# A group's later routing and scatters moved into the next group's steps, and a PSUM eviction moved to ScalarE

### Which function is being tuned?

```python
def ffn_ref(hidden, ...):
    h = rmsnorm(hidden, attn_norm_w)
    q, k, v = h @ q_w.T, h @ k_w.T, h @ v_w.T        # 16, 4 and 4 heads of 128
    q, k = rope(rmsnorm(q, q_norm_w)), rope(rmsnorm(k, k_norm_w))
    attn = softmax(causal(q k^T * scale)) v
    hidden = hidden + attn @ o_w.T
    tok = rmsnorm(hidden, ffn_norm_w)
    probs = softmax(tok @ gate_w.T)                  # 8 experts
    topv, topi = top_k(probs, 2)
    combine = topv / (sum(topv) + 1e-9) at topi
    moe = sum over experts of combine * ((silu(tok wg^T) * (tok wu^T)) wd^T)
    return hidden + moe
```

### What was edited?

For the first two groups routed, part 3 of the routing goes from step 14 to step 1 of the next group, the ranks from step 15 to step 2, and `place_rows` from steps 15 and 0 to steps 2 and 3. The third group's stay in steps 14 and 15. The eight scatters, one to a step in steps 1 to 8, stand in steps 4 to 8 with 1, 2, 2, 2 and 1 to a step. The two PSUM tiles of turned rows for the router are copied to SBUF by ScalarE in step 10, behind its squares, and no longer by VectorE; in the last group, behind the attention, VectorE still does it.

```diff
@@ -656,8 +656,9 @@
                         pool.wait_ge(w_hi4, E + t + 1)
                         nc.gpsimd.tensor_tensor(w3_lo[1][:, t], w3_raw[1][:, t], w3_hi[1][:, t].bitcast(F32),
                                                 ALU.subtract).then_inc(w_lo4p, 1)
-                if s.g >= 2 and 1 <= s.u <= 8:
-                    send(s.g - 2, s.u - 1)
+                if s.g >= 2 and 4 <= s.u <= 8:
+                    for j in ((0,), (1, 2), (3, 4), (5, 6), (7,))[s.u - 4]:
+                        send(s.g - 2, j)
                 if s.u == 4 * GB:
                     for j in range(3):
                         send(NG - 2, j)
@@ -890,6 +891,10 @@
                     if s.had(1):
                         act.wait_ge(g_ss, n)
                     nc.scalar.activation(sq[:], bank[0][:], ACT.Square, scale=SCALE).then_inc(g_sq, 1)
+                if s.u == 10 and not s.first:
+                    for k in range(KD):
+                        act.wait_ge(n_tp, 2 * (3 * NG + s.g - 1) + k + 1)
+                        nc.scalar.activation(h_t[:, k], bank[1 + k][:], ACT.Copy).then_inc(n_ev, 1)
                 if s.u == 12 and not s.first:
                     router_exp(s.g - 1)
                 if s.live(5):
@@ -1583,22 +1588,22 @@
                         if s.g >= 2:
                             dve.wait_ge(d_send[0], 16 * 2 * GB * (s.g - 1))
                         norm_rows(prev, done)
-                if s.u == 10:
+                if s.u == 10 and s.first:
                     for k in range(KD):
-                        if s.first:
-                            norm_weight(prev, done, k, 0, bank[1 + k])
-                        else:
-                            rows_turned(prev, done, k, bank[1 + k])
+                        norm_weight(prev, done, k, 0, bank[1 + k])
                 if s.u == 11 and not s.first:
                     routing_part(s.g - 1, 0, bank[2])
-                if 12 <= s.u <= 14 and not s.first:
+                if s.u in (12, 13) and not s.first:
                     routing_part(s.g - 1, s.u - 11)
-                if s.u == 15 and not s.first:
+                if s.u == 14 and s.g == NG - 1:
+                    routing_part(s.g - 1, 3)
+                if s.u == 15 and s.g == NG - 1:
                     place_rows(s.g - 1, 0)
-                    if s.g == NG - 1:
-                        place_rows(s.g - 1, 1)
-                if s.u == 0 and s.g >= 2:
-                    place_rows(s.g - 2, 1)
+                    place_rows(s.g - 1, 1)
+                if s.u == 1 and s.g >= 2:
+                    routing_part(s.g - 2, 3)
+                if s.u in (2, 3) and s.g >= 2:
+                    place_rows(s.g - 2, s.u - 2)
                 if s.u == 4 * GB:
                     first_tiles(0)
                 if s.u == 4 * GB + 2:
@@ -1988,7 +1993,7 @@
                         pe.wait_ge(g_vl, s.seq)
                     if s.u == 12 and not s.first:
                         pe.wait_ge(t_v0, 2 * s.g)
-                    if s.u == 0 and s.g >= 2:
+                    if s.u == 4 and s.g >= 2:
                         pe.wait_ge(s_v, GS * (s.g - 2) + 1)
                     token_product(bank[2][:], s.b, wkv_hi, wkv_lo, slice(HKV * DH, 2 * HKV * DH)).then_inc(g_vp, 1)
 
@@ -2076,7 +2081,10 @@
                 if s.u == 11 and not s.first:
                     pe.wait_ge(t_lt, s.g)
                     router_transposes(s.g - 1, bank[2])
-                if s.u == 15 and not s.first:
+                if s.u == 2 and s.g >= 2:
+                    pe.wait_ge(g_vl, GB * s.g + 1)
+                    ranks(s.g - 2, bank[2])
+                if s.u == 15 and s.g == NG - 1:
                     pe.wait_ge(g_vl, GB * (s.g + 1))
                     ranks(s.g - 1, bank[2])
```

### Where does the old version spend its time?

The page is one execution under the profiler, slowest core; times in us unless marked ns, Lnnn a source line. Parts: engine busy times, 40 slices in busy tenths (PEclk is TensorE's granted clock), DMA queues, the critical chain, the costliest instruction groups (busy, mean ns, idle before and its releaser), DMA issues.

```text
span 1276.2 us, 23086 instructions
## 1 busy us (share of the span) xinstructions
PE 1164.4 (91%) x7808; PEld 1045.7 (82%) x7808; DVE 780.1 (61%) x1639; ACT 655.5 (51%) x1866; POOL 507.2 (40%) x581
## 2 busy tenths in 40 slices
PE   6999999999999999899978999999999997688834
PEld 5888999999999999788867888888878886677833
DVE  3666454345434543566668878888888887564415
ACT  3554544444444444545546666666656655444412
POOL 4111311131113111433266666658856866313242
PEclk9999999999999999999989999999999999798957
DMA  9100000000000020220110860000001002244434
GB/s 337 50 1 2 18 1 17 1 1 1 18 1 1 1 84 1 99 100 18 31 53 1 275 213 2 1 1 18 17 2 55 22 5 51 71 133 138 144 92 132
DMA packets 50101, 70.43 MB, mean 55 GB/s; under 512 B 4555, under 2 KB 44235, under 8 KB 49003
## 3 DMA queue, kind: packets, MB, share of 16 engines
q1 hardware_dynamic: 46915, 60.56, 14.3%
q0 software_dynamic: 3072, 8.39, 2.1%
HBM read 41.12 MB, written 27.82 MB: 54 GB/s over the span
## 4 chain that ended last, share of the span: by engine, by line
PE 65%; DVE 9%; ACT 6%; issue 4%; POOL 4%; DMA 2%; another core or an unknown queue 2%; POOLq 0%; SPq 0%; ACTq 0%; DVEq 0%
PE bank L1735 11%; PE bank L1772 9%; PE bank L1923 7%; PE bank L1803 6%; PE bank L1980 5%; PE bank L1763 4%; PE bank L2113 4%; PE bank L1745 4%; PE bank L2072 2%; ACT p L878 2%; PE bank L2144 2%; PE bank L2007 2%; PE bank L1753 2%; PE bank L1864 2%
## 5 line engine op out<-in xcount | busy, mean ns | idle before, releaser
L553 POOL TENSOR_TENSOR p<-p,rinv 128x512 f32<-128x512 f32 x64 | 66.7, 1042 | 409.2 <-DVE rinv L1316 409.2
L878 ACT ACTIVATE p<-bank,nb,rq 128x128 f32<-128x128 f32 x256 | 113.9, 454 | 132.2 <-DVE nb L1529 132.2
L747 ACT ACTIVATE p<-bank,nmax 128x128 f32<-128x128 f32 x256 | 90.7, 367 | 117.1 <-DVE nmax L1304 117.1
L625 POOL TENSOR_TENSOR qr<-qr,rb 128x512 f32<-128x512 f32 x64 | 81.7, 1277 | 94.1 <-DVE rb L1490 93.4
L1735 PE MATMUL bank<-cur_hi,wqk_hi 128*128 128x512 f32 x256 | 108.7, 425 | 3.4 <-DVE cur_lo L1257 3.4
L1312 DVE COPY pt<-bank 128x512 f32<-128x512 f32 x64 | 44.2, 690 | 107.2 <-PE bank L1753 104.4
L1735 PE MATMUL bank<-cur_hi,wqk_lo 128*128 128x512 f32 x256 | 101.5, 397 | 0.0
L1735 PE MATMUL bank<-cur_lo,wqk_hi 128*128 128x512 f32 x256 | 101.3, 396 | 0.0
L756 ACT ACTIVATE o_hi<-bank,bqkv 128x512 fp32r<-128x512 f32 x64 | 44.2, 691 | 100.3 <-PE bank L1763 100.0
L1320 DVE SCALAR_TENSOR_TENSOR o_lo<-bank,bqkv,o_hi 128x512 fp32r<-128x512 f32 x64 | 48.0, 750 | 52.8 <-ACT o_hi L756 52.8
L1980 PE MATMUL bank<-wo_hi,o_hi 128*128 128x256 f32 x256 | 75.2, 294 | 3.9 <-DVE o_lo L1566 3.8
(11 more groups left out here) (259 smaller groups left out, 3869.9 us busy)
## 6 DMA issues: line engine op xcount, KB each, us to landing
token_scratch<-zeros SPq DMA_DIRECT2D x1, 13184.0 KB, 41.4
xs<-token_scratch SPq DMA_DIRECT2D x46, 128.0 KB, 2.1
wqk_raw<-in_wqk SPq DMA_DIRECT2D x8, 512.0 KB, 10.1
gate<-gates_scratch SPq DMA_DIRECT2D x8, 512.0 KB, 3.8
token_scratch<-eo SPq DMA_DIRECT2D x31, 128.0 KB
w_raw<-in_w SPq DMA_DIRECT2D x2, 1408.0 KB, 6.1
xres<-in_x SPq DMA_DIRECT2D x4, 512.0 KB, 9.0
wv_raw<-in_wv SPq DMA_DIRECT2D x8, 256.0 KB, 10.1
```

The costliest lines, as they stand in the source:

```text
L553: nc.gpsimd.tensor_tensor(p1[:, h % 2], p1[:, h % 2], rinv[:, h % 2].unsqueeze(2).broadcast_to([P, GB, T]), ALU.mult).then_inc(a_pn, 1)
L625: nc.gpsimd.tensor_tensor(qr[:, s.u % 2], qr[:, s.u % 2], rb[:], ALU.add).then_inc(g_qr, 1)
L747: last = nc.scalar.activation(p1[:, h % 2, b], bank[3][:, b * T:(b + 1) * T], ACT.Exp, bias=nmax[:, h % 2, b:b + 1], accum_out=rsum[:, h % ...
L878: last = nc.scalar.activation(p2[:, (s.u - 3) % 2, j], bank[3][:, j * T:(j + 1) * T], ACT.Exp, scale=rq[:, (s.u - 3) % 4, j:j + 1], bias=n ...
```

### What were the times without the change?

| | |
|---|---|
| median of 3 executions | 1282.51 us (1282.1 to 1283.61) |
| profiled execution, its own time | 1277.89 us |
| its span in the profile | 1276.2 us |
| busy in the span | PE 91%, PEld 82%, DVE 61%, ACT 51%, POOL 40% |
| stretch 811 to 1088 us (most of the second attention) | PE 260.37, DVE 224.73, ACT 174.75, POOL 187.95 us busy of 277; PE clock 0.99 |
| waits in that stretch, PE mask product (L2069) for ACT exponentials (L878) | 11.7 us, 12 times |

### What did the forecast say?

TensorE was taken to bound the second attention, with the VectorE and ScalarE loop hardly shorter. Index work -1.4, copies +0.3 and backlog +2.6 made +1.5 us, so 1284.0 us, 8 times in 10 between 1280.5 and 1287.0.

### Did it help?

Change in run time: +0.30%.

| | before | after |
|---|---|---|
| median of 42 executions each | 1282.56 us | 1286.63 us |
| ratio, 95% interval | | 1.0030 (1.0023 to 1.0037) |
| profiled execution, its own time | 1277.89 us | 1287.26 us |
| its span | 1276.2 us | 1285.4 us |

What follows compares the result with a forecast made beforehand.

Steps and rivals of the forecast that it cites:

- What bounds the stage: Second attention: TensorE bounds it, about 5.5 us a plain step, 8.3 a sequence's first; the VectorE and ScalarE loop hardly shorter.
- the queue of GpSimd would fill: Steps 5 to 7: two scatters each add 3.8 us against idle 0.18 + 2.01 us, leaving 1.6 to 1.8 us at step 8.
- What the backlog costs: After step 8: VectorE waits about 1.3 us for the keys' factor, delaying row maximum and mask; +2.6 us in two groups.
- The index work: Moved from the end of step 0 to step 3, where a long step hides it: 2 x 0.7 = 1.4 us saved.
- the later routing: About 1.3 us of VectorE, with the ranks, moved between plain steps: costs in steps 1 and 2 what it saves.
- The copies for the router: 1.2 us leaves VectorE, but its next subtraction waits for ScalarE, which gets the same: 0 to +0.2 us in three groups.
- the first term: The saving of 1.4 us from moving the index work out of step 0, 0.7 us in each of two groups.
- The strongest way to the other side: Slack in steps 8 and 9 swallows GpSimd's backlog; steps 10 and 0 shorten about 1 us in five places: 1278.5 us.

### Why was the prediction right in its direction and too small?

Forecast were 1284.0 us, 1.5 us more than before, with 0.58 on a time within 0.2% and 0.26 on one slower by more. Measured were 1286.63 us, 0.3% slower. A step is one of the 16 of a group in the pipeline, from one row maximum of VectorE to the next.

The main cause of the measured loss is the crowding of the scatters on GpSimd. In steps 5, 6 and 7 the change puts two scatters each where there was one, and each further one takes 1.26 us of GpSimd, which had 2.2 us of idle time there. So GpSimd comes into step 8 some 1.7 us late, and step 9 grows by 2.03 us in one group and 1.72 us in the other. With the scatters alone moved, and nothing else changed, the kernel took 1.0028 times the time before (1.0015 to 1.0042), against 1.0030 for the whole change. With three of each eight scatters left out, so that each step had one, it took 1.0003 times (0.9988 to 1.0017).

**What bounds the stage, and that the queue of GpSimd would fill: right.** The prediction read 0.4 us of slack between the factor for the keys and VectorE's use of it, and forecast a backlog of 1.6 to 1.8 us and a wait of about 1.3 us. Measured were a backlog of 1.66 us and waits of 1.45 and 1.10 us in the whole change, and of 1.08 and 1.09 us with the scatters alone moved.

**What the backlog costs: +2.6 us forecast, 3.4 measured with the scatters alone moved, 3.75 in the whole change.** The waits for the keys' factor came to 2.17 us with the scatters alone moved and to 2.55 us in the whole change, no more than forecast; what the prediction left out stands behind them. The last scatter is at the end of the same queue, and its source may not be overwritten before it lands, 2.5 us after its issue. Its landing holds the four products that make the next group's normed rows up to nearly the same moment, and 0.13 to 0.15 us beyond it. And those products took 2.33 to 2.36 us instead of 1.92, with the late GpSimd scaling `p` (the exponentials) for longer beside them: where the scaling overlapped them by 0.42 to 0.44 us they took 1.91 to 1.92 us, by 0.72 us 2.20 us, and by 0.84 to 0.88 us 2.33 to 2.36 us. So one cause has several ways to the same moment: with the keys' factor moved ahead in the queue the wait for it was gone, and a wait of 1.19 us for the last scatter took its place. With that scatter moved ahead too both waits were gone, and a 4-column product of VectorE took 1.30 us instead of 0.16, next to GpSimd's long operation. Step 9 stayed 1.6 us or more over the kernel before each time. Only fewer scatters helped, and even then 0.55 and 0.29 us remained. All of these 0.29 us and 0.43 of the 0.55 us are the longer products. A second buffer for the normed rows was not tried, and neither was an order that parts the two engines' operations.

**The index work (the rows' places in the DRAM table), "0.8 us, of which I put 0.7 on the path", two times: the step that failed.** Moved alone, on top of the moved scatters, it made step 0 shorter by 0.8 us and step 1 longer by 0.7 us, since VectorE then met a factor of GpSimd that was not ready, with a wait of 0.62 us. The 0.26 us of idle time of TensorE that the prediction took for its cost did go, but 0.35 us came back one step on. 1.4 us were forecast as saved, and none were. The place that it went to, in front of a long step, hid it in the next step, which became 0.8 us shorter. But VectorE then came sooner to the keys of the step behind and waited 0.50 us for GpSimd in one group and 0.16 us in the other, and the attention became 0.3 us longer in all.

**That the later routing costs in steps 1 and 2 what it saves in 14 and 15: right.** Steps 14 and 15 give back 1.3 to 1.4 us, and steps 0 to 2 together grow by 1.25 and 1.35 us. What the scatters alone (3.4 us) and the copies (taken at 0.3 us: 0.2 by the run with them back on VectorE, 0.5 by the growth of steps 10 to 12) leave of the 4.4 us is about 0.7 us for the whole of the moved routing, index work included, where the forecast had -1.4. In the whole change 0.37 us of this is step 9 of one group, which grew by 2.03 us and not by 1.66; there too VectorE had waited 0.34 us for the keys' factor in step 5.

**The copies for the router (moved from VectorE to ScalarE): right.** Forecast were 0 to 0.2 us in each of three groups, and putting them back on VectorE made the attention 0.2 us shorter.

**The sum.** -1.4 + 0.3 + 2.6 = +1.5 us was forecast. By the traces it is +0.7 + 0.3 + 3.4 = +4.4 us in the second attention, and the medians say +4.1. Of the 2.9 us between the two sums, 2.1 are the first term (the gain of 1.4 that was not there and 0.7 of cost in its place) and 0.8 the larger cost of the backlog. The range held the time, near its upper end.

**The strongest way to the other side** was that slack in steps 8 and 9 would take up the backlog. It did not. Step 8 gave back 0.37 us in one group and 0.06 in the other, no more than step 5 had lost. Nor did the shorter queue of VectorE shorten anything for good: step 10 became 0.2 us shorter and step 11 0.3 us longer, and step 0 became 0.7 us shorter and step 1 1.9 us longer (0.7 us of which also came with the index work moved alone).

### What carries over to other kernels?

Work is not free on an engine that is 40% busy over the span: read its idle time between the very steps that it moves to, add the new work up, and see how late the engine is at the next thing that another one needs. Then list everything behind it in that queue, the transfers whose source is written again among them, as taking away the first wait may only show the second. And before an idle time or a stretch of work is booked as saved, look for what the engine would meet next if it came that much sooner.

### What did the runs show of the hardware?

VectorE's and GpSimd's operations were longer where they ran side by side. VectorE's product `nb` on 4 columns took 1.28 and 1.30 us, and not 0.16, where it came just ahead of GpSimd's scaling of a 128x512 tile (1.05 us), and it ended with that scaling, within 0.04 us, in both groups. In the same place a 4-column addition of GpSimd took 0.74 us and not 0.19 under a 128x512 product of VectorE. That they share the way to SBUF is in the Trainium skill ("GPSIMD Engine Reference", 1. Specifications), which speaks of contention with VectorE's instructions that have two SBUF inputs. The two cases agree with this: both operations of VectorE there read two SBUF tiles. Why `nb`, which started 0.22 us ahead of the scaling, did not end ahead of it, no run here shows.

The four products of VectorE that make the normed rows (128x256 each, from two SBUF tiles) took 1.91 to 1.92 us where GpSimd's scaling ran beside them for 0.42 to 0.44 us, 2.20 us with 0.72 us of it, and 2.33 to 2.36 us with 0.84 to 0.88 us: longer by the further overlap. With the last scatter early the whole scaling ran beside them, took 1.27 to 1.29 us itself, and they took 2.45 us. No run here parts the two engines' operations, so that the overlap makes them longer is argued from these times.

An indirect scatter of 128 rows of 1 KB took GpSimd 1.06 us, and 0.96 + 0.30 us as the second of two, and landed 2.5 us after its issue began.
